# Product-key selection on VectorE spread over the slots: two lists a slot for each operation, each operation with its own count, ranks double-buffered

## The chip, the cores and the metric

The kernel runs on one core of one Trainium2 chip. The metric is the device time of one execution in microseconds (us). Five engines work side by side and wait for each other by semaphores: PE (TensorE matmul, its weight loads shown as PEld), DVE (VectorE), ACT (ScalarE), POOL (GpSimd) and SP (SyncE, used for the transfers at the start and the end).

## The reference, cut to what matters

A stack of six blocks works on an input of 8 sequences x 512 tokens x 128 channels: a gated expert block, attention, the expert block again, a product-key memory block, latent attention, and the product-key block again. The change lies in the product-key block (`_L1_ffn_ref`), which runs twice:

```python
h = (x @ W_in.T).reshape(B, T, H, HD)                     # 8 heads of 16
scores_a = einsum('bthd,hsd->bths', h, keys_a)            # 64 keys a head
scores_b = einsum('bthd,hsd->bths', h, keys_b)
top_a_s, top_a_i = top_k(scores_a, 16)
top_b_s, top_b_i = top_k(scores_b, 16)
prod_s = top_a_s[..., :, None] + top_b_s[..., None, :]    # 16 x 16 sums
top_scores, top_pos = top_k(prod_s_flat, 16)
weights = softmax(top_scores)                             # over the 16 chosen of 4096
expert_out = sigmoid(h . u) * sum(weights * expert_v[chosen])
out = layernorm(expert_out @ W_out.T) * ln_w + ln_b
```

## The kernel before, in words

The function is `peer_stage`, called for `peer_a` and `peer_b`. It doesn't gather experts. It finds for every token and head the threshold between rank 16 and rank 17 of the sums, then forms exp(score - threshold) for all 4096 experts, sets to zero what lies below 1 (that is, below the threshold), and multiplies by the expert table.

**The slots.** One call of `sequence` handles one sequence of 512 tokens in 128 slots (`for s in range(SLOTS)`), each with a pair of heads and a chunk of 128 experts. In a slot, PE's `sums` forms 128 x 1024 scores in one of three PSUM pairs (`DEPTH = 3`), ACT's `exponential` takes their exp to one of eight SBUF buffers, and a *masker* sets what lies below the threshold to zero. In every second (odd) slot PE's `mix` multiplies an older quad with the expert table (`MIX_LAG = 6` slots behind). `masker(p)` names the masker of a slot by a string that repeats: `D` is one instruction of DVE (L1608), `P` is two of POOL (L1686, L1689), and `A` is done by ACT and PE: ACT writes a Relu of the scores (L1867), PE subtracts it in PSUM one slot later (`lower`, L1728), and ACT takes the exp after that. In slots 21 to 118 the string is `PADAPDADPADDPDAD` (slot modulo 16), elsewhere `DADDDADD`. PE may form the scores of slot p only when the PSUM pair of slot p - 3 is free: after DVE's mask for a `D` slot, after the exp for a `P` slot, after the lowered exp for an `A` slot.

**The work ahead.** While a sequence runs through its slots (`main`), the same loop projects the one behind (`behind`) and finds the thresholds of the next (`ahead`). So there are 10 calls in a row with `ahead`, `main` and `behind` in various sets: the first has `ahead` alone (here called the lead-in), the next seven have `main` and `ahead`, then one has `main` without `ahead`, and the last only `behind`. The thresholds are found per tile of 128 tokens. Tile t begins in slot 21 + 24 t (`FIRST_TILE`, `PER_TILE`), and `at` counts slots from there:

- `key_scores` (PE, L1755, in its program order behind the `sums`, `lower` and `mix` of the slot): 8 of the 16 lists of 64 scores at `at` 0, the other 8 at `at` 9 (`HALF_AT`), both into the one PSUM bank `SIDE_BANK`; the next call waits until DVE has read that bank for the last time (`scores_used`).
- `find_tile` (DVE), for each half: 8 MAX8 (the 8 largest of a list, L1485) one slot later, 8 match-and-replace two slots after that (MATCH_VALUE_LOAD and MATCH_REPLACE8, L1490), 8 MAX8 for ranks 9 to 16 two slots after that (L1530). Each group of 8 is written out in one slot, right behind that slot's mask if it is a `D` slot.
- `candidates` (POOL, L1673, seven additions of the ranks in four slots, `at` 18 to 21), behind POOL's two mask instructions of the slot if it is a `P` slot.
- Heads (DVE): at `at` 25 two small instructions (L1535, L1537) and 8 MAX8, at 26 eight match-and-replace, at 28 eight MAX8.

A tile takes 32 slots and the next begins after 24, so that `at` 25 of a tile is `at` 1 of the next. The ranks lie in one buffer, `top`, so the first MAX8 of a tile waits until POOL has read those of the tile before (`cand_ready`). After the last tile, in slot 125 (`OFFSET`), DVE's `find_offset` makes the thresholds in a chain of 12 small instructions (L1549 to L1578). The waits inside DVE are on one count for everything (`Chain`).

The engines take instructions in their written order, which is the order of slots for each.

Of the kernel before, what the change touches and what calls it, by code (L numbers as in the profile page):

```python
# [22 lines left out]
P = 128  # L23
# [1284 lines left out]
def peer_stage(nc, name, x_all, psum, w):  # L1308
# [14 lines left out]
    with ExitStack() as ctx:  # L1323
# [15 lines left out]
        top = sb("top", [P, LISTS, TOPK])  # L1339
# [43 lines left out]
        top_ready = stage.sem("top_ready")  # L1383
        cand_ready = stage.sem("cand_ready")
# [74 lines left out]
        def sequence(seq, behind=True, main=True, ahead=True):  # L1459
# [17 lines left out]
            with nc.Block() as block:  # L1477

                @block.vector
                def _(dve):  # L1480
                    chain = Chain(dve, dve_step)

                    def largest(lists, target, source):
                        for n in lists:
                            chain.did(nc.vector.max(target(n), source(n)))  # L1485

                    def without(lists, target, found, source, read=None):

                        for n in lists:
                            last = nc.vector.match_replace(target(n), found(n), source(n), MASKED)  # L1490
                            if read is not None and n == lists[-1]:
                                last.then_inc(read, 1)
                            else:
                                chain.did(last)

                    def find_tile(t, at):
# [4 lines left out]
                        def rest_of(n):  # L1501
                            return rest[:, n, :]

                        def top_of(n, k):
                            return top[:, n, 8 * k:8 * k + 8]
# [4 lines left out]
                        def cand_of(h):  # L1510
                            return cand[:, h, 1:]

                        def cand_rest_of(h):
                            return cand_rest[:, h, 1:]


                        for half in range(2):
                            lists = range(half * HALF, (half + 1) * HALF)
                            if at == HALF_AT[half] + 1:
                                dve.wait_ge(scores_ready, 2 * t + half + 1)  # L1520
                                if t >= 1 and half == 0:
                                    dve.wait_ge(cand_ready, t)
                                largest(lists, lambda n: top_of(n, 0), score)
                            if at == HALF_AT[half] + 3:
                                chain.wait()
                                without(lists, rest_of, lambda n: top_of(n, 0), score, scores_used)
                            if at == HALF_AT[half] + 5:
                                dve.wait_ge(scores_used, 2 * t + half + 1)
                                for n in lists:
                                    nc.vector.max(top_of(n, 1), rest_of(n)).then_inc(top_ready, 1)  # L1530

                        heads = range(PK_HEADS)
                        if at == 25:
# [124 lines left out]
                def _(pool):  # L1658
                    def candidates(t, nth):


                        if nth == 0:
                            pool.wait_ge(top_ready, LISTS * (t + 1))
                            if t >= 1:
                                pool.wait_ge(cand_used, t)
# [507 lines left out]
```

## Time and profile before

| what | us |
|---|---|
| median of 3 runs | 5417.75 (5408.9 to 5429.46) |
| profiled execution, whole | 5401.13 |
| profiled execution, span | 5399.1 |
| around the span | 2.0 |
| ACT busy in the span | 3552.8 (66%) |
| PE busy in the span | 4655.3 (86%) |
| DVE busy in the span | 3428.1 (63%) |
| POOL busy in the span | 2567.5 (48%) |
| first instruction of `peer_a` (L1925, POOL) to the same of `peer_b` | 1511.64 to 3810.3 |

These are shares over six blocks with different limits. Only the two product-key blocks are touched; they hold `main` from about 1592 to 3085 us and the same again in `peer_b`, eight times some 187 us each. The granted clock of TensorE is 0.934 over the whole span.

### The profile page before, as it was taken

Reading aid. Unit: us, or ns where it says so; the run is one execution under the profiler, and the core shown is the slowest. Engines: PE = TensorE matmul, PEld = TensorE weight load, DVE = VectorE, ACT = ScalarE, POOL = GpSimd, SP = SyncE. Lnnn points to the kernel's source line nnn. Section 1 sums busy time; section 2 is a strip of 40 time slices with the busy share of each in tenths; the row PEclk is TensorE's granted clock in tenths of the full one; section 3 lists DMA queues with packets and bytes.
Section 4 is the critical chain, followed back from the end, with each engine's and each line's share of the span. In section 5 each row is a group of like instructions: output and inputs, shape, how many; then the busy total and the mean of one; then the engine's idle time right before and its main releaser. Section 6 shows DMA issues by size and latency. Waiting matters only on the chain. (4 is left out here: it accounts for less than half of the span.)

```text
span 5399.1 us, 78929 instructions
## 1 busy us (share of the span) xinstructions
PE 4655.3 (86%) x26284; PEld 1789.5 (33%) x26548; DVE 3428.1 (63%) x11708; ACT 3552.8 (66%) x5403; POOL 2567.5 (48%) x1706
## 2 busy tenths in 40 slices
PE   5889999997858888888988799999588888889887
PEld 3545555554522222222222144444222222222221
DVE  4756666665666766676767733333577766767677
ACT  2246666663229888888988733333298888889887
POOL 1143345541118558656856410000185586567564
PEclk9989999998979999999999978878699999999999
DMA  2000000000000000000000000000000000000000
GB/s 56 0 5 1 1 1 1 1 1 1 0 1 1 1 1 1 1 1 1 1 1 1 1 1 1 1 1 1 1 1 1 1 1 1 1 1 1 1 1 16
DMA packets 19121, 15.45 MB, mean 3 GB/s; under 512 B 6864, under 2 KB 17040, under 8 KB 18704
## 3 DMA queue, kind: packets, MB, share of 16 engines
q1 hardware_dynamic: 14160, 7.45, 0.5%
q8 instruction: 227, 3.72, 0.3%
q10 hardware_dynamic: 4544, 2.73, 0.2%
q14 instruction: 190, 1.56, 0.1%
HBM read 8.08 MB, written 2.10 MB: 2 GB/s over the span
## 5 line engine op out<-in xcount | busy, mean ns | idle before, releaser
L1852 ACT ACTIVATE peer_a_weight<-psum 128x1024 f32<-128x1024 f32 x1024 | 993.5, 1033 | 129.6 <-PE psum L1721 124.2
L1852 ACT ACTIVATE peer_b_weight<-psum 128x1024 f32<-128x1024 f32 x1024 | 993.6, 1033 | 128.0 <-PE psum L1721 122.6
L1608 DVE SCALAR_TENSOR_TENSOR peer_a_weight<-psum,peer_a_weight 128x1024 f32<-128x1024 f32 x574 | 688.9, 1218 | 389.6 <-ACT peer_a_weight L1852 387.5
L1608 DVE SCALAR_TENSOR_TENSOR peer_b_weight<-psum,peer_b_weight 128x1024 f32<-128x1024 f32 x574 | 688.8, 1218 | 388.5 <-ACT peer_b_weight L1852 386.3
L1721 PE MATMUL psum<-peer_a_split_t,table 128*128 128x512 bf16 x1923 | 565.9, 390 | 119.8 <-DVE peer_a_weight L1608 56.5
L1721 PE MATMUL psum<-peer_b_split_t,table 128*128 128x512 bf16 x1923 | 567.2, 390 | 117.9 <-DVE peer_b_weight L1608 54.9
L1686 POOL TENSOR_SCALAR peer_b_mask<-peer_b_weight 128x1024 bf16<-128x1024 f32 x184 | 509.2, 2768 | 167.4 <-ACT peer_b_weight L1852 157.3
L1686 POOL TENSOR_SCALAR peer_a_mask<-peer_a_weight 128x1024 bf16<-128x1024 f32 x184 | 509.2, 2767 | 167.3 <-ACT peer_a_weight L1852 157.2
L1743 PE MATMUL psum<-peer_a_weight,w_expert 128*32 128x512 f32 x4096 | 549.6, 612 | 10.0 <-DVE peer_a_weight L1608 9.3
L1743 PE MATMUL psum<-peer_b_weight,w_expert 128*32 128x512 f32 x4096 | 548.8, 611 | 10.0 <-DVE peer_b_weight L1608 9.3
L944 ACT ACTIVATE att_probs<-psum,att_neg_max 128x128 f32<-128x128 f32 (+3 forms) x512 | 270.9, 529 | 331.0 <-DVE att_neg_max L690 330.3
L1266 ACT ACTIVATE lat_probs_t<-psum 128x256 f32<-128x256 f32 (+3 forms) x512 | 196.1, 438 | 440.8 <-PE psum L1195 440.8
L690 DVE TENSOR_REDUCE att_neg_max<-psum 128x1 f32<-128x128 f32 (+3 forms) x512 | 249.5, 487 | 349.6 <-PE psum L875 347.4
L1085 DVE TENSOR_REDUCE lat_neg_max<-psum 128x2 f32<-128x256 f32 (+3 forms) x256 | 198.9, 818 | 426.9 <-PE psum L1172 426.9
L1689 POOL TENSOR_TENSOR peer_b_weight<-peer_b_weight,peer_b_mask 128x1024 f32<-128x1024 f32 x184 | 393.1, 2137 | 15.3
L1689 POOL TENSOR_TENSOR peer_a_weight<-peer_a_weight,peer_a_mask 128x1024 f32<-128x1024 f32 x184 | 393.1, 2137 | 15.3
L873 PE MATMUL psum<-att_xn_t,att_query_t 128*128 128x128 f32 (+3 forms) x1024 | 387.2, 460 | 3.5 <-ACT att_query_t L923 3.3
L1721 PEld LDWEIGHTS psum<-peer_a_split_t,table 128*128 128x128 bf16 x2048 | 154.9, 99 | 668.1 <-issue 237.8
L1721 PEld LDWEIGHTS psum<-peer_b_split_t,table 128*128 128x128 bf16 x2048 | 155.2, 99 | 666.5 <-issue 236.8
L1867 ACT ACTIVATE peer_b_below<-psum 128x1024 bf16<-128x1024 f32 x266 | 273.2, 1027 | 39.9 <-PE psum L1721 38.1
L1867 ACT ACTIVATE peer_a_below<-psum 128x1024 bf16<-128x1024 f32 x266 | 273.2, 1027 | 39.9 <-PE psum L1721 38.1
L1185 PE MATMUL psum<-lat_masked,lat_key_t 32*128 32x512 f32 (+3 forms) x1024 | 246.8, 574 | 16.9 <-ACT lat_probs_t L1266 16.1
(390 smaller groups left out, 7408.7 us busy)
## 6 DMA issues: line engine op xcount, KB each, us to landing
out<-x_all SPq DMA_DIRECT2D x1, 2048.0 KB, 8.7
w_V<-in_V ACTq DMA_DIRECT2D x1, 512.0 KB, 9.0
w_att_Wv<-in_att_Wv ACTq DMA_DIRECT2D x1, 512.0 KB, 7.5
w_K<-in_K SPq DMA_DIRECT2D x1, 512.0 KB, 7.2
w_keys_diag<-in_keys_diag ACTq DMA_DIRECT2D x1, 512.0 KB, 7.8
w_att_Wo<-in_att_Wo SPq DMA_DIRECT2D x1, 512.0 KB, 10.5
wq_t<-in_att_Wq_t ACTq DMA_DIRECT2D x1, 512.0 KB, 10.4
w_expert<-in_expert SPq DMA_DIRECT2D x1, 512.0 KB, 8.7
```

Of the source, the lines that this page charges most:

```text
L690: nc.vector.reduce_max(neg_max[:, s % RING:s % RING + 1], banks[SCORES[s % DEPTH]][:, 0:width(s)], AX_X, negate=True).then_inc(max_ready, 1)
L873: nc.tensor.matmul(bank[:, 0:width(s)], query_t[:, h % 2, i * P:(i + 1) * P], key_t[:, lane, 0:width(s)], start=True, stop=False)
L944: nc.scalar.activation(probs[:, s % RING, 0:width(s)], banks[SCORES[s % DEPTH]][:, 0:width(s)], ACT.Exp, bias=neg_max[:, s % RING:s % RING ...
L1085: nc.vector.reduce_max(neg_max[:, quad % 2, i, 2 * pair:2 * pair + 2], psum[:, 2 * pair:2 * pair + 2, 0:(i + 1) * P], AX_X, negate=True).t ...
L1185: nc.tensor.matmul(banks[TURNED_SCORES[v % DEPTH]][:, 0:(TILES - j) * P], key_t[rows, seq % 2, j * P:(j + 1) * P], masked[rows, quad % MAS ...
L1608: nc.vector.scalar_tensor_tensor(e, pair_banks(s), 0.0, e, ALU.is_ge, ALU.mult).then_inc(dve_weight, 1)
L1686: nc.gpsimd.tensor_scalar(mask[:], e, 1.0, None, ALU.is_ge).then_inc(pool_mask, 1)
L1689: nc.gpsimd.tensor_tensor(e, e, mask[:], ALU.mult).then_inc(pool_weight, 1)
L1721: last = nc.tensor.matmul(pair_banks(p)[:, k, :], w["table"][:, h + k, c, :], split_t[:, h + k, :], start=True, stop=True)
L1743: last = nc.tensor.matmul(banks[MIX_BANK][32 * k:32 * (k + 1), :], w["expert"][:, c, :], weight[:, p % RING, k % 2, :], start=(c == 0), st ...
L1852: nc.scalar.activation(weight[:, p % RING, :, :], pair_banks(p), ACT.Exp).then_inc(ready, 1)
L1867: nc.scalar.activation(below[:, nth % 2, :, :], pair_banks(s), ACT.Relu, scale=-STEEP).then_inc(below_ready, 1)
```

## The change

Nothing of the arithmetic changes, nor the number of MAX8 and match-and-replace instructions. Instead of 8 lists in one slot, each operation takes 2 lists a slot over four slots: MAX8 from `at` 1 (`FIND`), match-and-replace from 3 (`DROP`), the second MAX8 from 5 (`FIND_NEXT`), counted from the start of each half, and the same way for the heads at 28 to 31, 29 to 32 and 30 to 33. Each operation waits for its own count of its own list (`found`, `scores_used`, `top_ready`, `head_found`, `cand_used`, `best_ready`) instead of the common one. `top` becomes two buffers, chosen by `t % 2`, so that the first MAX8 of a tile waits for POOL's candidates of the tile before the last. The second half begins at `at` 11 instead of 9, POOL's candidates at 20 instead of 18, the heads at 28 instead of 25. Tiles begin every 22 slots instead of 24 and take 34 instead of 32. `find_offset` comes to slot 21 + 66 + 34 = 121 instead of 125. `LAST_TILE_END`, up to which the busy string of maskers holds, stays at slot 119.

```diff
-        top = sb("top", [P, LISTS, TOPK])
+        top = sb("top", [P, 2, LISTS, TOPK])
...
-        FIRST_TILE, PER_TILE, TILE_STEPS, HALF_AT = 21, 24, 32, (0, 9)
+        FIRST_TILE, PER_TILE, TILE_STEPS, HALF_AT = 21, 22, 34, (0, 11)
+        FIND, DROP, FIND_NEXT, CANDIDATES, HEADS_AT = 1, 3, 5, 20, 28
-        LAST_TILE_END = FIRST_TILE + (TILES - 1) * PER_TILE + 26
+        LAST_TILE_END = FIRST_TILE + (TILES - 1) * PER_TILE + 32
...
+                        def two(at, first, start=0):
+                            n = 2 * (at - first)
+                            return range(start + n, start + n + 2) if 0 <= n < HALF else ()
                         for half in range(2):
-                            lists = range(half * HALF, (half + 1) * HALF)
-                            if at == HALF_AT[half] + 1:
-                                dve.wait_ge(scores_ready, 2 * t + half + 1)
-                                if t >= 1 and half == 0:
-                                    dve.wait_ge(cand_ready, t)
-                                largest(lists, lambda n: top_of(n, 0), score)
-                            if at == HALF_AT[half] + 3:
-                                chain.wait()
-                                without(lists, rest_of, lambda n: top_of(n, 0), score, scores_used)
-                            if at == HALF_AT[half] + 5:
-                                dve.wait_ge(scores_used, 2 * t + half + 1)
-                                for n in lists:
-                                    nc.vector.max(top_of(n, 1), rest_of(n)).then_inc(top_ready, 1)
+                            since = at - HALF_AT[half]
+                            for n in two(since, FIND, half * HALF):
+                                if n == half * HALF:
+                                    dve.wait_ge(scores_ready, 2 * t + half + 1)
+                                if n == 0 and t >= 2:
+                                    dve.wait_ge(cand_ready, t - 1)
+                                nc.vector.max(top_of(n, 0), score(n)).then_inc(found, 1)
+                            for n in two(since, DROP, half * HALF):
+                                dve.wait_ge(found, LISTS * t + n + 1)
+                                if n == 0 and t >= 1:
+                                    dve.wait_ge(top_ready, LISTS * t)
+                                nc.vector.match_replace(rest_of(n), top_of(n, 0), score(n),
+                                                        MASKED).then_inc(scores_used, 1)
+                            for n in two(since, FIND_NEXT, half * HALF):
+                                dve.wait_ge(scores_used, LISTS * t + n + 1)
+                                nc.vector.max(top_of(n, 1), rest_of(n)).then_inc(top_ready, 1)
...
-                        if at == 25:
+                        if at == HEADS_AT:
                             dve.wait_ge(cand_ready, t + 1)
...
-                            largest(heads, lambda h: best_of(h, 0), cand_of)
-                        if at == 26:
-                            chain.wait()
-                            without(heads, cand_rest_of, lambda h: best_of(h, 0), cand_of, cand_used)
-                        if at == 28:
-                            dve.wait_ge(cand_used, t + 1)
-                            largest(heads, lambda h: best_of(h, 1), cand_rest_of)
+                        for h in two(at, HEADS_AT):
+                            nc.vector.max(best_of(h, 0), cand[:, h, 1:]).then_inc(head_found, 1)
+                        for h in two(at, HEADS_AT + 1):
+                            dve.wait_ge(head_found, PK_HEADS * t + h + 1)
+                            if h == 0 and t >= 1:
+                                dve.wait_ge(best_ready, PK_HEADS * t)
+                            nc.vector.match_replace(cand_rest[:, h, 1:], best_of(h, 0), cand[:, h, 1:],
+                                                    MASKED).then_inc(cand_used, 1)
+                        for h in two(at, HEADS_AT + 2):
+                            dve.wait_ge(cand_used, PK_HEADS * t + h + 1)
+                            nc.vector.max(best_of(h, 1), cand_rest[:, h, 1:]).then_inc(best_ready, 1)
...
-                            if 18 <= at < 18 + (len(ROW_LENS) + 1) // 2:
-                                candidates(t, at - 18)
+                            if CANDIDATES <= at < CANDIDATES + (len(ROW_LENS) + 1) // 2:
+                                candidates(t, at - CANDIDATES)
...
-                            pe.wait_ge(scores_used, n)
+                            pe.wait_ge(scores_used, HALF * n)
```

## Rows read from the trace of the kernel before

**Rows 1.** Costliest groups: busy us, mean ns, idle before them and its releaser

```profile
L1852 ACT ACTIVATE peer_a_weight<-psum 128x1024 f32<-128x1024 f32 x1024 | 993.5, 1033 | 129.6 <-PE psum L1721 124.2
...
L1608 DVE SCALAR_TENSOR_TENSOR peer_a_weight<-psum,peer_a_weight 128x1024 f32<-128x1024 f32 x574 | 688.9, 1218 | 389.6 <-ACT peer_a_weight L1852 387.5
```

**Rows 2.** Stretches: length, busy PE, PEld, DVE, ACT, POOL, clock: sequence; its slots 20-127

```profile
1779.00:1966.00 187.00, 162.70 (x910) 43.00 (x924) 134.19 (x512) 164.75 (x181) 128.84 (x80) 0.98 0.00 1
1810.00:1957.00 147.00, 131.78 (x721) 31.39 (x738) 105.56 (x456) 135.57 (x146) 125.66 (x78) 1.00 0.00 1
```

**Rows 3.** Waits of ACT and PE, 1810 to 1957: total us, times, longest

```profile
ACT peer_a_weight L1852 <- PE psum L1721: 5.4, 16, 0.4
ACT peer_a_below L1867 <- PE psum L1721: 5.3, 7, 1.1
...
PE psum L1728 <- ACT peer_a_below L1867: 9.1, 16, 0.9
PE psum L1721 <- DVE peer_a_weight L1608: 3.3, 8, 0.8
```

**Rows 4.** Timeline of DVE where tile 1 meets tile 2

```profile
1882.16 0.08 DVE L1490 MATCH_VALUE_LOAD peer_a_cand_rest<-peer_a_best,peer_a_cand 128x8 f32 x1
...
1885.19 0.98 DVE L1485 MAX8 peer_a_best<-peer_a_cand_rest 128x8 f32<-128x49 f32 x8
1886.09 1.20 DVE L1608 SCALAR_TENSOR_TENSOR peer_a_weight<-psum,peer_a_weight 128x1024 f32<-128x1024 f32 x1
```

**Rows 5.** Timeline of ACT, several stretches: start, duration, idle before

```profile
1827.19 1.02 ACT L1852 ACTIVATE peer_a_weight<-psum 128x1024 f32<-128x1024 f32 x1 [0.41 <-PE psum L1721]
...
1845.44 1.02 ACT L1867 ACTIVATE peer_a_below<-psum 128x1024 bf16<-128x1024 f32 x1 [0.86 <-PE psum L1721]
...
1856.60 1.02 ACT L1867 ACTIVATE peer_a_below<-psum 128x1024 bf16<-128x1024 f32 x1 [0.33 <-PE psum L1721]
1857.89 2.99 ACT L1852 ACTIVATE peer_a_weight<-psum 128x1024 f32<-128x1024 f32 x3 [0.27 <-PE psum L1721]
...
1872.09 1.94 ACT L1852 ACTIVATE peer_a_weight<-psum 128x1024 f32<-128x1024 f32 x2
...
1890.13 1.02 ACT L1867 ACTIVATE peer_a_below<-psum 128x1024 bf16<-128x1024 f32 x1 [1.12 <-PE psum L1721]
...
1904.36 1.02 ACT L1852 ACTIVATE peer_a_weight<-psum 128x1024 f32<-128x1024 f32 x1 [0.40 <-PE psum L1721]
```

**Rows 6.** Timeline of PE around key scores, and in slots 65, 66 and 87

```profile
1822.73 1.02 PE L1755 MATMUL psum<-w_keys_diag,peer_a_h_t 128*128 128x512 f32 x2
...
1825.01 0.60 PE L1728 MATMUL psum<-peer_a_below,w_minus_ident_bf 128*128 128x512 bf16 x2 [0.83 <-ACT peer_a_below L1867]
...
1843.85 1.12 PE L1755 MATMUL psum<-w_keys_diag,peer_a_h_t 128*128 128x512 f32 x2
...
1870.45 1.06 PE L1743 MATMUL psum<-peer_a_weight,w_expert 128*32 128x512 f32 x8
1871.45 0.61 PE L1721 MATMUL psum<-peer_a_split_t,table 128*128 128x512 bf16 x2
...
1902.19 0.60 PE L1728 MATMUL psum<-peer_a_below,w_minus_ident_bf 128*128 128x512 bf16 x2 [0.68 <-ACT peer_a_below L1867]
```

**Rows 7.** Timeline of POOL: mask of slot 40, candidates of tile 0

```profile
1839.04 2.77 POOL L1686 TENSOR_SCALAR peer_a_mask<-peer_a_weight 128x1024 bf16<-128x1024 f32 x1
1841.89 2.14 POOL L1689 TENSOR_TENSOR peer_a_weight<-peer_a_weight,peer_a_mask 128x1024 f32<-128x1024 f32 x1
1843.99 1.17 POOL L1673 TENSOR_TENSOR peer_a_cand<-peer_a_top 128x40 f32<-128x40 f32 x5
```

**Rows 8.** Waits of DVE in the lead-in of peer_a, 1511 to 1592

```profile
DVE peer_a_edge L1535 <- POOL peer_a_cand L1673: 7.6, 4, 1.9
...
DVE peer_a_top L1485 <- PE psum L1755: 3.4, 5, 1.6
```

**Rows 9.** Timeline of ACT at the end of a sequence

```profile
1960.57 0.58 ACT L1857 COPY peer_a_mixed<-psum 128x512 f32<-128x512 f32 x1 [3.33 <-PE psum L1743]
```

More of the change, by code:

```diff
@@ L1383, in peer_stage @@
         top_ready = stage.sem("top_ready")
+        found = stage.sem("found")
+        head_found = stage.sem("head_found")
+        best_ready = stage.sem("best_ready")
         cand_ready = stage.sem("cand_ready")
@@ L1481, in _ @@
                     chain = Chain(dve, dve_step)
-                    def largest(lists, target, source):
-                        for n in lists:
[L1485 to L1494, printed above, removed]
                     def find_tile(t, at):
@@ L1504, in top_of @@
                         def top_of(n, k):
-                            return top[:, n, 8 * k:8 * k + 8]
+                            return top[:, t % 2, n, 8 * k:8 * k + 8]
                         def best_of(h, k):
                             return best[:, t, h, 8 * k + 1:8 * k + 9]
[L1510 to L1514, printed above, removed]
+                        def two(at, first, start=0):
+                            n = 2 * (at - first)
+                            return range(start + n, start + n + 2) if 0 <= n < HALF else ()
@@ L1527, in find_tile @@
-                            if at == HALF_AT[half] + 5:
-                                dve.wait_ge(scores_used, 2 * t + half + 1)
-                                for n in lists:
-                                    nc.vector.max(top_of(n, 1), rest_of(n)).then_inc(top_ready, 1)
-                        heads = range(PK_HEADS)
-                        if at == 25:
+                            since = at - HALF_AT[half]
[5 more added lines that the diff above has]
+                                nc.vector.max(top_of(n, 0), score(n)).then_inc(found, 1)
@@ L1537, in find_tile @@
                             chain.did(nc.vector.tensor_copy(best[:, t, :, 0], cand[:, :, 0]))
-                            largest(heads, lambda h: best_of(h, 0), cand_of)
-                        if at == 26:
-                            chain.wait()
-                            without(heads, cand_rest_of, lambda h: best_of(h, 0), cand_of, cand_used)
-                        if at == 28:
-                            dve.wait_ge(cand_used, t + 1)
-                            largest(heads, lambda h: best_of(h, 1), cand_rest_of)
+                        for h in two(at, HEADS_AT):
[9 more added lines that the diff above has]
+                            nc.vector.max(best_of(h, 1), cand_rest[:, h, 1:]).then_inc(best_ready, 1)
                     def find_offset():
                         chain.wait()
+                        dve.wait_ge(best_ready, TILES * PK_HEADS)
                         chain.did(nc.vector.tensor_tensor(offset[:], best[:, :, :, TOPK - 1],
@@ L1664, in candidates @@
                             if t >= 1:
-                                pool.wait_ge(cand_used, t)
-                        lists = top[:].rearrange("p (h s) k -> p h s k", s=2)
+                                pool.wait_ge(cand_used, PK_HEADS * t)
+                        lists = top[:, t % 2, :, :].rearrange("p (h s) k -> p h s k", s=2)
                         a, b = lists[:, :, 0, :], lists[:, :, 1, :]
```

## The prediction

> **What bounds the kernel now.** I read the page first: the change touches only the two product-key blocks, so the shares over the whole span say nothing. In the groups by cost the reader is to see that ACT's exponential is the largest item and sat idle little before it, and that DVE's mask, the only large DVE item, waited 387.5 us for ACT in each block [rows 1]. DVE is the one that waits. Next come the busy times by stretch. In slots 20 to 127 of one sequence ACT is busy 135.57 of 147 us, PE 131.78, POOL 125.66 and DVE 105.56 [rows 2]. So ACT sets the pace, PE and POOL are close behind, and the work that the change spreads lies on the engine with the most room. TensorE's granted clock is 1.00 there, the level of 2.4 GHz, so no step below counts on it.
>
> What can be won in a slot is therefore ACT's idle time. The view of waits gives it: 5.4 + 5.3 = 10.7 us in these 108 slots, all for PE's scores. Why was PE late? The same view says: 9.1 us for ACT's own Relu, and only 3.3 us for DVE's masks, in 8 waits [rows 3]. So 3.3 us a sequence is about what DVE can be blamed for. There are 7 sequences with both main and ahead in a block, 14 in all, and 1 us in each is 14 us, or 0.26%. Faster or slower by under 0.5% (27 us) is about what a measurement of this kernel can't tell from no change.
>
> **Term 1, the spread on DVE.** The number of instructions stays. What goes is the bunch: where tile 1 meets tile 2, sixteen match-and-replace pairs run from 1882.16 to 1885.19, eight MAX8 behind them, and the next mask starts only at 1886.09 [rows 4]. That is 3.9 us without a mask in slots of some 1.4 us (187 us over 128 slots, the seam included). ACT pays later: its Relu of slot 78 waits 1.12 us. Where tile 0 meets tile 1 the pattern of maskers is kinder, and ACT loses 0.33 and 0.27 us [rows 5]; tile 2 to 3 has the same place in the pattern of 16. Together 1.12 + 2 x 0.60 = 2.3 us a sequence. After the change the worst slot has two MAX8 for heads, two pairs for heads, two pairs and two MAX8 for lists at once: by the 3.03 us for sixteen pairs a pair takes 0.19, by 0.90 us from 1885.19 to 1886.09 a MAX8 takes 0.11 [rows 4], so 4 x 0.19 + 4 x 0.11 = 1.2 us. Two such slots between masks still fit, as at most 7 of 16 slots hold a 1.22 us mask [rows 1] on DVE. I take all of 2.3 as won. Bounds: 0 (the gaps come back elsewhere) and the whole 3.3.
>
> The added waits, one for nearly each MAX8 and pair, I cost at nothing: each is for an instruction at least two places back on the same queue, and DVE starts such instructions without a gap today: the mask at 1886.09 carries a wait for ACT and starts before the last MAX8's 0.98 us are over [rows 4]. Bounds: 0, or 48 waits a tile with the 0.03 us that ACT needs behind a PE result (1872.06 to 1872.09, below): 4 x 48 x 0.03 = 5.8 us of DVE a sequence. DVE's room, 147 - 105.56 = 41 us [rows 2], covers that.
>
> **Term 2, PE's key scores move, too.** This is what the words of the change don't say. Each call takes PE 1.02 to 1.12 us [rows 6], some 1.06. What it costs ACT depends on the slot. Today the second halves stand in slots 30, 54, 78 and 102, all 14 or 6 modulo 16. There PE has to wait for a Relu anyway: behind the key scores of slot 30 it still sat 0.83 us idle before the lowering, against 0.68 us where there are no key scores (slot 87) [rows 6]. ACT's gap behind it (slot 32) is 0.41, the same as the 0.40 at slot 88 without them [rows 5]. So the call is free there. The first halves stand in 21, 45, 69 and 93, 5 or 13 modulo 16, behind a mix, and cost ACT 0.86 us (slot 46) [rows 5].
>
> With 22 slots a tile and the second half at 11, the second halves go to 32, 54, 76 and 98: modulo 16, places 0, 6, 12 and 2. Only 54 stays free. For slot 32 read its double in the pattern, slot 64: mix of slot 65 from 1870.45, scores of slot 66 from 1871.45 to 1872.06 [rows 6], and ACT's exponential of 66 at 1872.09 [rows 5]. PE is just in time, with 0.03 us to spare. Another 1.06 us of PE ahead of it is 1.06 us of ACT idle. For places 12 and 2 I lay the rows out in the same way and take 1.0 and 0.9, as estimates. Sum 2.9 us where it was nothing. The first halves go to 21, 43, 65 and 87: places 5 (as before), 11, 1 and 7. At 65 the same just-in-time rows give 1.06; at 87 the call joins the chain Relu, lowering, mix, scores that already leaves ACT 0.40 idle, and adds its full 1.06; at 43 I take 1.0. Against 3 x 0.86 that is 0.5 more. Term 2 is +3.4 us a sequence. Bounds: 0, as slot 30, and 3 x 1.12 + 3 x (1.12 - 0.86) = 4.1.
>
> **Term 3, the lead-in.** With `ahead` alone nothing hides DVE's waits. It waits 7.6 us in four for POOL's candidates and 3.4 us for key scores, 1.6 of them before the first list [rows 8]. With two rank buffers and the heads seven slots into the next tile, three of the four waits of 1.9 go. But in their place DVE meets the next key scores, behind six MAX8 instead of behind the heads. The waits that remain of the 3.4 are 1.8 over four; the largest, after eight MAX8, is about 1.0, and behind six it is about 1.3, three times. The small ones, 0.8 in all, go. So -5.7 + 3.9 - 0.8 = -2.6 us a block, -5 in all; bounds 0 and -13.
>
> **Term 4, the end of a sequence.** The offset chain moves from slot 125 to 121. ACT idles 3.33 us before the last copy [rows 9]; a mask of 1.22 [rows 1] and a mix of 1.06 [rows 6] is the least, so 1.0 could be won. The same chain now delays the masks of 122 to 124, behind which PE still has scores to make, which it hadn't after 125. I take 0; bounds -1.0 and +1.0 a sequence.
>
> **Term 5, POOL's candidates.** They move with the tile. In tile 0 the last addition falls into slot 44, behind POOL's mask there: slot 40's mask ends 1843.99 [rows 7], three parts of the candidates follow (estimate 1.6, from 1.17 for five additions and two larger ones), then 5 us of mask, then the last addition: about 1850.8. DVE comes to the heads at about 1850, and waits up to 1 us; the mask of slot 50 is next, and has that much room. I take 0; bound +1 us in tiles 0 and 2.
>
> **Sum.** (-2.3 + 3.4) x 14 = +15, and -5: +10 us. The profiled execution took 5401.13 us, 2.0 of them around the span, and lies 17 us under the median. On its own time the sum gives 5411; on the median of the runs, 5428.
>
> **The rivals.** *Faster: the bubbles go and nothing takes their place.* Then Term 2 costs nothing, as PE has 147 - 131.78 = 15 us idle [rows 2] to take the calls up: -2.3 x 14 - 5 = -37 us, 5380; with 3.3, 5366. For it speaks slot 30, against it the 0.86 at slot 46. The Trainium skill has the rule behind this rival: Perfetto Trace Analysis, section Optimizing Scalar/DVE Operations, says that where Scalar or Vector isn't saturated but makes bubbles on other engines, breaking up its instructions may let work finish sooner. By that rule alone the time would be 5380; the trace agrees that the bunch makes the 1.12 us bubble, and nothing in it shows yet what breaking it up does. Chance 0.22.
>
> *Slower: the gaps of DVE move instead of going.* Lists now stand in front of most masks, and PE is just in time at many places. If small delays give back what the bunch cost, Term 1 is 0: +3.4 x 14 - 5 = +43, 5460. The point from which it decides is a gain of 1.1: below that the sum passes 27 us. For it speaks that PE is ahead by only 0.03 us in places, against it DVE's 41 us of room. Chance 0.20, and 0.05 more for POOL's candidates being on the path in two tiles (+28 on the sum, 5456).
>
> *The change does nothing to ACT:* the waits for Relus, 9.1 of PE's idle [rows 3], stay, DVE's idle is only dealt out differently; 5413 by the lead-in alone. It falls in with my forecast, within 0.5%: chance 0.53 for both.
>
> **Numbers.** Predicted 5428. The range takes Term 1 at 3.3 with half of Term 2 for the low end, (-3.3 + 1.7) x 14 - 5 - 14 (Term 4) = -41, 5377; for the high end the slower rival, 5460. Forecast alone: 5395 to 5445. Faster 0.22, same 0.53, slower 0.25.
>
> **What would show it.** In the profile after: DVE's waits before the masks less lumpy, and PE's waits for DVE well under 3.3 us a sequence (Term 1). ACT gaps of about 1 us behind key scores in slots 32, 76 and 98, and 43, 65 and 87 (Term 2); if these are 0.4 or less, I am wrong, and the faster rival holds. POOL waits of DVE in the lead-in once instead of four times (Term 3). A gap of some 3.3 us still at the seam (Term 4). It is wrong, too, if DVE's heads wait for POOL inside the sequences by more than 1 us a tile.

## The result and the profile after

The change made the kernel slower by about half a per cent: 5446.46 us (5432.79 to 5456.28) against 5413.45 (5408.90 to 5430.25), medians of 13 runs each, a ratio of 1.0053 with a 95% interval of 1.0041 to 1.0064. The forecast of 5428 lies 18 us under that. It had "within 0.5%" as the likeliest case, and the result stands on the edge of that and of "slower". The prediction also took a difference of that size as one that a measurement of this kernel can't tell from none; with 13 runs of each it can.

The profiled execution of after has a span of 5445.7 us, 46.6 more than before's. Not all of that is the change: the stage between the two product-key blocks, which it doesn't touch, took 753.29 us against 734.94 and varied between 725 and 759 in the profiles of all the kernels below. The blocks tell more. From a block's first exponential to its last it is 1498.71 and 1498.55 us after, 1480.85 and 1479.65 before; the lead-in ahead of it is 79.13 and 79.49 after, 82.83 and 82.57 before.

The costliest group, answering to [rows 1]:

```profile
L1848 ACT ACTIVATE peer_a_weight<-psum 128x1024 f32<-128x1024 f32 x1024 | 994.1, 1031 | 158.8 <-PE psum L1717 155.1
```

The exponential itself got no dearer (1031 ns where it was 1033); it waits longer for PE's scores, 155.1 us where it was 124.2. Slots 20 to 127 of one sequence took 147 us [rows 2]; now 151:

```profile
1806.00:1957.00 151.00, 132.76 (x726) 32.76 (x742) 107.87 (x457) 135.81 (x148) 126.05 (x78) 0.99 0.00 1
```

ACT's work is the same (135.81 us against 135.57). The granted clock is 0.99 where it was 1.00: a little, but new. The waits of ACT and PE in that stretch (total us, times, longest), answering to [rows 3]:

```profile
ACT peer_a_weight L1848 <- PE psum L1717: 10.2, 20, 1.4
...
ACT peer_a_below L1863 <- PE psum L1717: 4.4, 4, 1.5
PE psum L1717 <- DVE peer_a_weight L1604: 3.7, 6, 1.9
```

ACT waits 14.6 us where it waited 10.7, and what the spread was to remove, PE's wait for masks, is 3.7 where it was 3.3, though 1.9 of it is a single wait at the end of the sequence. So I laid every sequence out by ACT's starts, slot by slot, and took the mean over the 14 sequences that are both main and ahead. This table is my own reading of the traces, the difference to before in us:

| between slots | 31-36 | 47-58 | 64-80 | 80-90 | 90-96 | 96-104 | 104-112 | 121 to next 0 | whole sequence |
|---|---|---|---|---|---|---|---|---|---|
| before, us | 7.07 | 15.70 | 23.26 | 12.94 | 8.81 | 11.16 | 10.27 | 20.92 | 190.13 |
| after | +2.13 | -0.42 | -0.23 | +0.71 | -0.74 | +0.38 | -0.24 | +1.10 | +2.70 |

The stretches left out agree with before to about 0.01 us, each as a whole; single slots in them gain or lose up to 0.9 us, which a slot near by takes back. 14 x 2.70 - 3.70 - 3.08 (the lead-ins) = +31 us, and the runs say 33. Two places hold the loss, slots 31 to 36 (2.13 x 14 = 30) and the end (1.10 x 14 = 15); all the others together gain 0.54 a sequence.

**Slot 32.** First before, then after, ACT's timeline (start, duration, operation, idle before):

```profile
1824.81 1.98 ACT L1852 ACTIVATE peer_a_weight<-psum 128x1024 f32<-128x1024 f32 x2
...
1831.88 2.88 ACT L1852 ACTIVATE peer_a_weight<-psum 128x1024 f32<-128x1024 f32 x3
```

```profile
1821.12 1.98 ACT L1848 ACTIVATE peer_a_weight<-psum 128x1024 f32<-128x1024 f32 x2
1824.23 1.02 ACT L1848 ACTIVATE peer_a_weight<-psum 128x1024 f32<-128x1024 f32 x1 [1.14 <-PE psum L1717]
1826.43 1.02 ACT L1863 ACTIVATE peer_a_below<-psum 128x1024 bf16<-128x1024 f32 x1 [1.18 <-PE psum L1717]
1827.97 1.94 ACT L1848 ACTIVATE peer_a_weight<-psum 128x1024 f32<-128x1024 f32 x2 [0.51 <-PE psum L1717]
...
1830.70 2.88 ACT L1848 ACTIVATE peer_a_weight<-psum 128x1024 f32<-128x1024 f32 x3
```

The same stretch takes 7.07 us before (1824.81 to 1831.88) and 9.58 after. PE's timeline there, after, answering to slot 30 in [rows 6]:

```profile
1821.32 0.61 PE L1724 MATMUL psum<-peer_a_below,w_minus_ident_bf 128*128 128x512 bf16 x2 [2.00 <-ACT peer_a_below L1863]
1821.86 1.37 PE L1739 MATMUL psum<-peer_a_weight,w_expert 128*32 128x512 f32 x8
1823.16 1.04 PE L1717 MATMUL psum<-peer_a_split_t,table 128*128 128x512 bf16 x2
1823.99 1.92 PE L1751 MATMUL psum<-w_keys_diag,peer_a_h_t 128*128 128x512 f32 x2
1825.69 0.70 PE L1717 MATMUL psum<-peer_a_split_t,table 128*128 128x512 bf16 x2
```

and the stretches (length, busy PE, PEld, DVE, ACT, POOL, granted clock) of after:

```profile
1816.00:1822.50 6.50, 4.31 (x29) 1.04 (x26) 4.91 (x20) 6.50 (x10) 6.33 (x5) 1.00 0.00 0
1822.50:1825.90 3.40, 3.40 (x9) 1.11 (x6) 0.94 (x1) 1.62 (x2) 2.40 (x2) 0.50 0.00 0
1825.90:1830.00 4.10, 3.93 (x26) 0.86 (x24) 1.34 (x3) 3.06 (x4) 4.02 (x2) 1.00 0.00 0
```

In the old layout the key scores of slot 30 filled PE's pause while ACT makes its three copies, and the pause ahead of the lowering was 0.83 us [rows 6]. With the call moved to slot 32 PE idles 2.00 us there, and then the granted clock is 0.50 for 3.4 us, the level of 1.2 GHz: in just those microseconds the chain of scores and key scores must run, and the same two matmuls of key scores take 1.92 us instead of 1.02. In 11 of the 14 sequences the clock falls like this and the stretch takes 9.4 to 9.6 us. In the other three it takes 7.93. There PE's pause is the same 2.00 us, but the clock stays at 1.00; PE's timeline of the fourth sequence, and its stretch:

```profile
2212.17 0.61 PE L1724 MATMUL psum<-peer_a_below,w_minus_ident_bf 128*128 128x512 bf16 x2 [2.00 <-ACT peer_a_below L1863]
...
2214.15 1.02 PE L1751 MATMUL psum<-w_keys_diag,peer_a_h_t 128*128 128x512 f32 x2
```

```profile
2212.00:2216.00 4.00, 3.83 (x23) 1.12 (x24) 2.31 (x6) 3.33 (x5) 3.66 (x3) 1.00 0.00 0
```

So the pause goes before the fall, but a pause of this length doesn't bring it every time. What else decides stays open.

**The end.** DVE after:

```profile
1948.44 0.21 DVE L1545 TENSOR_TENSOR peer_a_offset<-peer_a_best 128x32 f32<-128x32 f32 x1
...
1950.77 0.30 DVE L1574 TENSOR_TENSOR peer_a_split<-peer_a_offset_rest,peer_a_split 128x32 bf16<-128x32 f32 x1
1950.90 3.48 DVE L1604 SCALAR_TENSOR_TENSOR peer_a_weight<-psum,peer_a_weight 128x1024 f32<-128x1024 f32 x3
```

and ACT after, answering to [rows 9]:

```profile
1952.82 1.02 ACT L1863 ACTIVATE peer_a_below<-psum 128x1024 bf16<-128x1024 f32 x1 [1.46 <-PE psum L1717]
1954.35 2.86 ACT L1848 ACTIVATE peer_a_weight<-psum 128x1024 f32<-128x1024 f32 x3 [0.51 <-PE psum L1717]
1959.65 0.59 ACT L1853 COPY peer_a_mixed<-psum 128x512 f32<-128x512 f32 x1 [2.44 <-PE psum L1739]
```

The offset chain holds DVE from 1948.44 to 1950.90, three masks stand in a row behind it, and ACT loses 1.46 + 0.51 us ahead of the seam (where one sequence ends and the next begins), of which the seam's gap gives back 3.33 - 2.44 = 0.89. In 2 of the 14 sequences the clock falls in slot 124 too, behind PE's pause for the first of the three masks; their ends take some 1.8 us longer than the others.

### The profile page after: what moved, and what is told of

It is laid out like the page before. It is cut to its first block and busy times, and to the rows that moved or that the text cites. A ratio compares the mean times of both kernels' runs of the same rounds, so it can differ in the third digit from the quotient of the medians.

```text
span 5445.7 us, 79025 instructions
## 1 busy us (share of the span) xinstructions
PE 4678.7 (86%) x26284; PEld 1812.9 (33%) x26548; DVE 3433.0 (63%) x11708; ACT 3552.6 (65%) x5403; POOL 2571.3 (47%) x1706
## 5 line engine op out<-in xcount | busy, mean ns | idle before, releaser
L1848 ACT ACTIVATE peer_b_weight<-psum 128x1024 f32<-128x1024 f32 x1024 | 993.9, 1031 | 161.9 <-PE psum L1717 158.2
L1848 ACT ACTIVATE peer_a_weight<-psum 128x1024 f32<-128x1024 f32 x1024 | 994.1, 1031 | 158.8 <-PE psum L1717 155.1
```

What stands on the lines that cost most here:

```text
L1848: nc.scalar.activation(weight[:, p % RING, :, :], pair_banks(p), ACT.Exp).then_inc(ready, 1)
```

## The experiments

In the expectations, theory A puts the loss on the two places above, with the spread itself as a gain; the rivals put it on the spread lists, or on PE's time alone. The edits are to the changed kernel, for e6 and e7 to the kernel before. What the lead-ins and the table's sequences add up to for each kernel agrees with its ratio to within 9 us, except for e7 (below).

**e1, the spread alone**, in the old slots:

```diff
-        FIRST_TILE, PER_TILE, TILE_STEPS, HALF_AT = 21, 22, 34, (0, 11)
-        FIND, DROP, FIND_NEXT, CANDIDATES, HEADS_AT = 1, 3, 5, 20, 28
+        FIRST_TILE, PER_TILE, TILE_STEPS, HALF_AT = 21, 24, 32, (0, 9)
+        FIND, DROP, FIND_NEXT, CANDIDATES, HEADS_AT = 1, 3, 5, 18, 25
...
-        LAST_TILE_END = FIRST_TILE + (TILES - 1) * PER_TILE + 32
+        LAST_TILE_END = FIRST_TILE + (TILES - 1) * PER_TILE + 26
```

> The spread alone: two lists a slot, own counts and two rank buffers as in the change, but every slot as before (tiles every 24 slots, second half at 9, candidates at 18, offset in slot 125; heads from 25, two a slot). Theory A (the spread is worth Term 1, the loss comes from the moved key scores and the moved offset chain): the irregular ACT gaps of tiles 1 to 3 go, 2.3 us a sequence, 14 x 2.3 = 32 us faster, ratio about 0.994; no fall of the clock in slots 29 to 33. Theory B (the gaps of DVE move instead of going): 0 to 0.5 us a sequence, ratio 0.998 to 1.001.

Measured: 5419.83 against 5409.29, ratio 1.0021 (1.0009 to 1.0032). That lies above both forecasts (0.994, and 0.998 to 1.001). The spread alone wins nothing. Where the tiles meet it moved the sequence by -0.42, +0.35 and -0.42 us; at the end it cost 0.93, as the last heads now reach slot 123 just ahead of the offset chain; the lead-in grew by 2.3 and 2.9 us. ACT's timeline of e1 shows the gap where tile 1 meets tile 2:

```profile
1889.23 4.72 ACT L1848 ACTIVATE peer_a_weight<-psum 128x1024 f32<-128x1024 f32 x5 [0.35 <-PE psum L1717]
1895.29 1.02 ACT L1863 ACTIVATE peer_a_below<-psum 128x1024 bf16<-128x1024 f32 x1 [1.34 <-PE psum L1717]
```

It is 1.34 us, no smaller than the 1.12 of the bunch [rows 5]. DVE has room over the sequence, but not in these slots: three of four are masked by DVE, and with heads and lists between them the masks of slots 74, 75 and 77 come 0.8 to 1.7 us late. Theory A fell here: the spread isn't the gain that it took it for.

**e2, slot 32's key scores back in slot 30**, for tile 0 only:

```diff
+        def half_at(t):
+            return (0, 9) if t == 0 else HALF_AT
...
-                            since = at - HALF_AT[half]
+                            since = at - half_at(t)[half]
...
-                            if at in HALF_AT:
-                                key_scores(t, HALF_AT.index(at))
+                            if at in half_at(t):
+                                key_scores(t, half_at(t).index(at))
```

> The changed kernel with one call moved back: tile 0's second key scores in slot 30 instead of 32 (its MAX8 and match-and-replace two slots earlier). Theory A (a call in slot 30 keeps PE busy while ACT makes its three copies; without it PE stops for 2.0 us, the clock falls to 1.2 GHz and the chain of slots 31 to 33 runs at half speed): slots 31 to 36 fall from 9.21 us to the 7.07 of the kernel before, 2.1 us a sequence, 30 us in all against the changed kernel, ratio to the kernel before about 0.9995. Theory B (slots 31 to 36 are longer because the lists of tile 0 stand there two a slot): they stay above 8.5 us, ratio above 1.003.

Measured: 5421.31, ratio 1.0022 (1.0011 to 1.0032), where 0.9995 was expected. Slots 31 to 36 are back at 7.07 us in all 14 sequences, and the granted clock stays at 1.00 there. About three fifths of the loss goes by moving one call of PE, and the lists behind it, by two slots. That it isn't more lies at the end of the sequence, which now costs 1.55 us instead of 1.10: the clock falls in slots 124 and 125 in 8 of the 14 sequences, where it was 2 in after.

**e3, the offset chain back in slot 125:**

```diff
-        OFFSET = FIRST_TILE + (TILES - 1) * PER_TILE + TILE_STEPS
+        OFFSET = FIRST_TILE + (TILES - 1) * PER_TILE + TILE_STEPS + 4
```

> The changed kernel with the offset chain back in slot 125. Theory A (in slot 121 the chain delays masks behind which PE still has scores to make; the net price is what the segments show, +1.94 in slots 121 to 127 and -0.84 behind): 1.1 us a sequence, 15 us in all less than the changed kernel, ratio to the kernel before about 1.0025. Theory B (the heads of the last tile, now up to slot 120, delay those masks, wherever the chain stands): no gain, ratio 1.005.

Measured: 5412.56, ratio 1.0010 (1.0000 to 1.0019). The end of the sequence is as before, 1.10 us saved. It came out better than the 1.0025 expected. In this profile the clock fell at slot 32 in 7 sequences instead of 11, though PE's pause there is 1.99 us in all 14 (31 to 36 took 8.73 us on average), and at the end in none.

**e4, PE's pause filled with a second, useless call** of the same key scores in slot 30, the real one staying in 32. It separates the clock from the place: PE gets more work.

```diff
+                            if main and t == 0 and at == 9:
+                                pe.wait_ge(scores_used, HALF)
+                                nc.tensor.matmul(banks[SIDE_BANK], h_t[:, 0:P], w["keys_diag"][:, BANK:2 * BANK],
+                                                 start=True, stop=True)
```

> The changed kernel with work added: in slot 30 PE makes tile 0's second key scores once more into the same bank (nobody reads them), and again in slot 32 as the change has it. Theory A (the clock): PE no longer stops for 2.0 us, the clock stays at 2.4 GHz, slots 31 to 36 take 7.07 + 1.06 = 8.1 us instead of 9.21, so that one more matmul call makes the kernel about 1.1 x 14 = 15 us faster than the changed one, ratio to the kernel before about 1.0025. Theory B (it is the place of the call in the chain and PE's lack of reserve that cost 2.1): 9.2 us or more, ratio 1.005 or above.

Measured: 5432.01, ratio 1.0040 (1.0025 to 1.0054). Slots 31 to 36 take 7.93 us in every one of the 14 sequences. PE's timeline of e4:

```profile
1818.31 1.08 PE L1813 MATMUL psum<-w_keys_diag,peer_a_h_t 128*128 128x512 f32 x2
...
1820.90 0.60 PE L1724 MATMUL psum<-peer_a_below,w_minus_ident_bf 128*128 128x512 bf16 x2 [1.08 <-ACT peer_a_below L1867]
...
1822.87 1.02 PE L1751 MATMUL psum<-w_keys_diag,peer_a_h_t 128*128 128x512 f32 x2
```

and the granted clock of the stretch that holds slot 32:

```profile
1820.00:1824.00 4.00, 3.10 (x16) 0.96 (x16) 2.74 (x5) 3.60 (x4) 3.83 (x2) 1.00 0.00 0
```

The lowering waits 1.08 instead of 2.00 us, the clock stays at 1.00, the real call takes 1.02 instead of 1.92, and the stretch takes 1.28 us less than after's mean (9.21). What is left over before, 7.93 - 7.07 = 0.86, is the plain price of the call in slot 32. So the clock is 1.28 x 14 = 18 us of the loss in these slots, and this one added piece of work removes it there.

The kernel as a whole gained less than the 15 us that theory A expected: the intervals of its 1.0040 and of after's 1.0053 overlap, and a sequence is 0.58 us shorter, not 1.28. The end takes the rest: it costs 1.87 us instead of 1.10, as the clock falls in slots 124 and 125 in 9 of the 14 sequences. One of these falls:

```profile
2143.70:2147.00 3.30, 3.30 (x13) 0.74 (x6) 1.39 (x2) 1.64 (x2) 0.00 (x0) 0.50 0.00 0
```

With the offset chain in slot 125 (e3, e5) there is no such fall.

**e5, both repairs** (e2 and e3 together).

> The changed kernel with both repairs: tile 0's second key scores in slot 30 and the offset chain in slot 125. If the two costs are separate they add: a sequence takes 192.83 - 2.13 - 1.10 = 189.6 us against 190.13 before, 14 x 0.53 = 7 us faster, and the lead-ins some 3.6 us shorter each: 15 us faster than the kernel before, ratio about 0.997. If one of them hides the other (say, PE's clock at the seam decides both): 1.000 to 1.002.

Measured: 5409.66 against 5424.29, ratio 0.9972 (0.9958 to 0.9987). A sequence is 0.59 us shorter than before's, the lead-ins 3.4 us shorter on average. The two repairs save 3.29 us a sequence, about what e2 (1.48) and e3 (1.62) save alone, and no clock falls in either place. Without these two costs the change is a small gain.

**e6, the new slots with the old bunch:** the kernel before with two rank buffers and the tile's new timing.

```diff
-        FIRST_TILE, PER_TILE, TILE_STEPS, HALF_AT = 21, 24, 32, (0, 9)
+        FIRST_TILE, PER_TILE, TILE_STEPS, HALF_AT = 21, 22, 34, (0, 11)
...
+        top = sb("top", [P, 2, LISTS, TOPK])
...
-                        if at == 25:
+                        if at == 28:
```

> The slots of the change with the bunches of before: tiles every 22 slots, second half at 11, candidates at 20, heads at 28, offset in slot 121, two rank buffers, but eight lists in one slot and the heads in slots 28, 29 and 31. Theory A (the moved slots cost 3.2 us a sequence and the spread gives back 0.5): slots 31 to 36 take 9.2 us as in the changed kernel, slots 121 to 128 about 1 us more than before, ratio 1.006 to 1.008. Theory B (it is the spread that loses): ratio 1.002 or less.

Measured: 5442.58, ratio 1.0031 (1.0016 to 1.0046). The sequence is 2.01 us longer. Theory A's 9.2 us in slots 31 to 36 did not come: it is 7.93 in 12 of 14 sequences. PE's timeline of e6 shows what differs:

```profile
1824.01 1.04 PE L1723 MATMUL psum<-peer_a_split_t,table 128*128 128x512 bf16 x4 [0.45 <-DVE peer_a_weight L1610]
...
1826.73 0.61 PE L1730 MATMUL psum<-peer_a_below,w_minus_ident_bf 128*128 128x512 bf16 x2 [1.69 <-ACT peer_a_below L1869]
```

The bunch makes PE wait 0.45 us earlier, and the pause ahead of the lowering is 1.69 us, not 2.00. The pause is the same in all 14 sequences; the granted clock stays at 1.00 behind it in 12 and falls in two, where the stretch takes 9.45. So in these profiles the fall came more often with the spread (11 of 14 in after, 7 in e3) than without it (2 of 14); that masks which come in time let PE run ahead, to stand still longer in one piece, is how I read these rows, and isn't shown. In the new slots the spread is worth -0.98 us where the tiles meet (e6 against after, slots 47 to 112), and gives 1.05 back at the clock and 0.86 at the end.

**e7, the kernel before with its key scores in kinder slots** (first halves 22, 46, 70, 94, second 30, 54, 78, 102):

```diff
-        FIRST_TILE, PER_TILE, TILE_STEPS, HALF_AT = 21, 24, 32, (0, 9)
+        FIRST_TILE, PER_TILE, TILE_STEPS, HALF_AT = 22, 24, 31, (0, 8)
-        LAST_TILE_END = FIRST_TILE + (TILES - 1) * PER_TILE + 26
+        LAST_TILE_END = FIRST_TILE + (TILES - 1) * PER_TILE + 25
...
-                busy = ahead and FIRST_TILE <= p < LAST_TILE_END
+                busy = ahead and FIRST_TILE - 1 <= p < LAST_TILE_END
```

> The kernel before with all its tiles one slot later and the second half at 8 instead of 9, so that the second key scores stay in slots 30, 54, 78 and 102 and the first go to 22, 46, 70 and 94: all eight in places 6 and 14 of the pattern, where PE waits for a Relu anyway. Nothing else moves but DVE's and POOL's lists by a slot; the offset chain stays in 125. Theory A (the place of the call sets its cost): the four ACT gaps of 0.86 to 0.92 us go, 3.5 us a sequence, 48 us in all, ratio about 0.991. Theory B (PE has no reserve, and the call costs its 1.06 us wherever it stands): ratio 0.998 to 1.002.

Measured: 5458.28, ratio 1.0069 (1.0051 to 1.0086): missed by far. The gaps behind the key scores did go (-0.58, -0.37 and -0.74 us in tiles 0, 1 and 3). But slots 64 to 80 got 3.18 us longer. DVE's timeline of e7 there, and ACT's:

```profile
1882.90 1.78 DVE L1535 TENSOR_TENSOR peer_a_edge<-peer_a_cand 128x8 f32<-128x8 f32 x1
...
1889.65 0.21 DVE L1490 MATCH_REPLACE8 peer_a_rest<-peer_a_top,psum 128x64 f32<-128x64 f32 x1
1889.78 1.21 DVE L1608 SCALAR_TENSOR_TENSOR peer_a_weight<-psum,peer_a_weight 128x1024 f32<-128x1024 f32 x1
```

```profile
1891.70 1.02 ACT L1852 ACTIVATE peer_a_weight<-psum 128x1024 f32<-128x1024 f32 x1 [3.05 <-PE psum L1721]
1894.53 1.02 ACT L1867 ACTIVATE peer_a_below<-psum 128x1024 bf16<-128x1024 f32 x1 [1.81 <-PE psum L1721]
```

Moved by one slot, heads and lists fall between the same two masks: 1882.90 to 1889.78 is 6.9 us without a mask, where it was 3.9 [rows 4]. Of these 3.0 us more, 1.6 are the first instruction alone, which took 1.78 us instead of 0.16 (see the last section). Behind the late masks PE stands for 3.58 us, and then its clock falls; PE's timeline and the stretch:

```profile
1891.05 0.61 PE L1721 MATMUL psum<-peer_a_split_t,table 128*128 128x512 bf16 x2 [3.58 <-DVE peer_a_weight L1608]
```

```profile
1891.55:1894.90 3.35, 3.35 (x12) 1.00 (x12) 3.35 (x14) 1.39 (x2) 3.27 (x2) 0.50 0.00 0
```

It falls there in all 14 sequences. So the 3.18 us are the price of the bunch in this place, of its slow first instruction and of the clock together; no run parts them. The bunch has no fixed price; it has one at each place. (The profile's sequences make 51 us of it, the runs 37; the difference stays open.)

**e8, one rank buffer:**

```diff
-                            return top[:, t % 2, n, 8 * k:8 * k + 8]
+                            return top[:, 0, n, 8 * k:8 * k + 8]
...
-                                if n == 0 and t >= 2:
-                                    dve.wait_ge(cand_ready, t - 1)
+                                if n == 0 and t >= 1:
+                                    dve.wait_ge(cand_ready, t)
```

> The changed kernel with one rank buffer instead of two, so that a tile's first MAX8 waits for POOL's candidates of the tile before. Theory A (the two buffers are what lets tiles overlap: heads come after the next tile's lists): DVE stands in slots 44, 66 and 88 until POOL has made the candidates some 3 to 5 us later, masks behind it are late by that, 5 us a sequence and more, ratio 1.015 to 1.03. Theory B (the second buffer only matters in the lead-in): 3 to 6 us a block there, ratio within 0.002 of the changed kernel's 1.0053.

Measured: 5595.92, ratio 1.0329 (1.0305 to 1.0352), more than theory A's 1.03. DVE's waits in one sequence of e8:

```profile
DVE peer_a_top L1513 <- POOL peer_a_cand L1669: 16.9, 3, 7.5
```

With tiles 22 slots apart POOL's last addition stands behind one of its masks when the next lists are due. In the new timing the second buffer is needed; what it is worth in the old one, no run measured.

**e9, spread and kinder slots together:**

```diff
-        FIRST_TILE, PER_TILE, TILE_STEPS, HALF_AT = 21, 22, 34, (0, 11)
-        FIND, DROP, FIND_NEXT, CANDIDATES, HEADS_AT = 1, 3, 5, 20, 28
+        FIRST_TILE, PER_TILE, TILE_STEPS, HALF_AT = 22, 24, 32, (0, 8)
+        FIND, DROP, FIND_NEXT, CANDIDATES = 1, 3, 5, 17
...
+        LAST_TILE_END = FIRST_TILE + (TILES - 1) * PER_TILE + 25
+        OFFSET = 125
...
+            HEADS_AT = 23 if main else 26
...
+                busy = ahead and FIRST_TILE - 1 <= p < LAST_TILE_END
```

> Both halves of what the runs before showed, in one kernel: all eight key scores in places 6 and 14 of the pattern (tiles from slot 22, every 24 slots, second half at 8), two lists a slot with own counts and two rank buffers, candidates at 17, heads from 23 (from 26 in the lead-in), offset chain in slot 125. Theory A (cheap places for the calls and a spread are worth having together; the eight lists in one slot were what made the run with the free slots slow): the gaps behind the first key scores go (about 0.6, 0.4, 0.9 and 0.7 us in tiles 0 to 3) and the meeting of tiles 1 and 2 is no worse than before, 2 to 2.5 us a sequence, 28 to 35 us, ratio 0.993 to 0.995. Theory B (with the call out of the way DVE's local load where tiles 1 and 2 meet, in places 10 to 13, is the bound however it is spread): slots 64 to 80 longer by 1 us or more, ratio 0.998 to 1.002.

Measured: 5369.51 (5365.63 to 5371.80) against 5415.67, ratio 0.9909 (0.9890 to 0.9929). It beats both kernels. A sequence is 3.00 us shorter than before's: the gaps of the key scores are gone as in e7, and slots 64 to 80, which e7 made 3.18 us longer, are 0.84 us shorter, with no fall of the clock. The waits of 147 us of one sequence:

```profile
ACT peer_a_weight L1849 <- PE psum L1718: 6.9, 19, 1.0
...
PE psum L1718 <- DVE peer_a_weight L1605: 0.8, 2, 0.4
ACT peer_a_below L1864 <- PE psum L1718: 0.7, 1, 0.7
```

ACT waits 7.6 us for PE where before waited 10.7, and PE 0.8 for masks where it was 3.3 [rows 3]. Beside e1, which has the spread in the old slots, a sequence is 3.58 us shorter: so much the kinder slots are worth once the lists are spread. How much of the difference to e7 is the spread's own isn't shown, as the heads also begin two slots earlier here (23 instead of 25), and their first instruction takes 0.49 us where it took e7 1.78.

## Why the prediction missed its size

The sum was +10 us, the measured difference 33. Term 2's own parts (1.06 + 1.0 + 0.9 and 0.5) make 3.5 and not 3.4, which is 1 us on the sum, and the lower end of its "forecast alone", 5395, is not 0.5% below the median of before, which is 5391. By its own steps:

- **Term 1, the spread (-2.3 us a sequence): mis-sized.** Alone in the old slots it is worth 0.49 where the tiles meet (e1), in the new slots 0.98 (e6 against after). The step that failed is "Two such slots between masks still fit": I counted DVE's room over the whole pattern, and where three of four slots are masked by DVE it has none. PE's waits for DVE were to fall well under 3.3; they are 3.7, and 1.8 without the one at the end. The Trainium skill, Perfetto Trace Analysis, section Optimizing Scalar/DVE Operations, says breaking up an unsaturated engine's instructions may let work finish sooner; here a bunch of instructions was broken up, not an instruction. e1's 1.0021 against before disagrees; e9's 0.9909 beside e7's 1.0069 agrees as far as it goes, as these two differ in the heads' slots, too. What decides is where the pieces then fall.
- **Term 2, the key scores (+3.4).** The mechanism was right: ACT's gaps behind them are 0.73 us in slot 44, 0.98 in 66, 0.81 in 78, 1.35 in 88 (0.40 of it as before) and 0.34 in 98. With the old bunch the whole move costs 1.52 (e6's table without its end), less than half of the 3.4: the first halves only replace gaps of 0.86 by like ones, slot 98 costs 0.38 for an estimated 0.9, and the gap at 78 takes the place of the bunch's 1.12. Terms 1 and 2 were each too large and cancelled, which is luck: without slot 32 the prediction has them at about 0, and outside slots 31 to 36 and the end they made -0.54 a sequence.
- **Slot 32, within Term 2 (1.06): the step that missed most.** Its own price is 0.86 (e4, e6). But "TensorE's granted clock is 1.00 there, so no step below counts on it" took the clock of before as given, when the step moved just the work that kept PE busy. It cost 2.13 on average, 1.28 x 14 = 18 us a kernel more than without the fall. The row with the 0.83 us of idle [rows 6] was read for what the call costs there, not for what its absence would leave. I had no rival for the clock.
- **Term 4, the offset chain (0, bounds 1.0 each way).** +1.10, just past its upper bound: 15 us. The cost was named, three masks behind the chain, and the even value between the bounds was the wrong choice: the spread put the last heads into the slots just ahead of the chain, too. With the old heads and the chain in 121 the end costs 0.24 (e6); with the spread and the chain in 125, 0.01 (e3). About 0.25 of the 1.10 is the clock, which fell there in 2 of 14 sequences (1.8 x 2 / 14).
- **Term 3, the lead-in (-2.6 a block).** -3.70 and -3.08. As said there, one wait for POOL stays of four (1.9 us), and the waits for key scores grow (7.2 us, where it was 3.4 [rows 8]):

```profile
DVE peer_a_top L1513 <- PE psum L1751: 7.2, 5, 1.6
...
DVE peer_a_edge L1526 <- POOL peer_a_cand L1669: 1.9, 1, 1.9
```

- **Term 5, POOL's candidates (0).** DVE's heads of tile 0 wait 0.74 us, under the 1 us forecast, and slots 47 to 58 are no longer for it.

The slower rival named the right sign and a part of the cause: delays did come where PE is just in time. But it took Term 1 as nothing over the whole sequence, with the loss spread out; in fact two places lose 45 us a kernel, and the rest gains.

## What to carry to other kernels

Before moving a call, ask of the row it leaves: how long does its engine now stand still, and what runs right behind that pause? Room on an engine counts slot by slot between its due instructions, not over a sequence; spreading work only pays where those slots have it. And test the move of each engine's calls apart: here spread alone (1.0021) and kinder slots alone (1.0069) both lost, and the two together, with the heads two slots earlier, won 0.9%. And count a fall of the clock over many sequences before you put a price on it: the same pause brought it in some of them and not in others.

## What was not expected of the hardware

Work added to PE made a stretch shorter: e4's useless call takes 1.08 us of PE, no clock falls to 0.50 behind it, and slots 31 to 36 take 1.28 us less than in after. Ahead of the same lowering the pauses were 0.83 (before) and 1.08 us (e4) with no fall in 14 sequences, 1.69 us (e6) with a fall in 2, 1.99 us (e3) with one in 7, and 2.00 us (after) with one in 11. The saving didn't stay whole: with no fall at slot 32 and the offset chain in 121 (e2, e4) more sequences had one at the end.

A DVE instruction of 128x8 took up to eleven times as long, depending on which POOL instruction ran beside it and since when. The edge maximum of DVE where tile 1 meets tile 2 took 0.16 us before, beside POOL's TENSOR_SCALAR; in e7, a little later in the sequence, 1.78 us, from 1882.90 (its row stands above), beside POOL's TENSOR_TENSOR. DVE and POOL of before, and POOL of e7:

```profile
1878.87 0.16 DVE L1535 TENSOR_TENSOR peer_a_edge<-peer_a_cand 128x8 f32<-128x8 f32 x1
```

```profile
1877.79 2.77 POOL L1686 TENSOR_SCALAR peer_a_mask<-peer_a_weight 128x1024 bf16<-128x1024 f32 x1
```

```profile
1882.52 2.13 POOL L1689 TENSOR_TENSOR peer_a_weight<-peer_a_weight,peer_a_mask 128x1024 f32<-128x1024 f32 x1
```

It ends with POOL's instruction (1884.68 and 1884.65), as if it had stood behind it. In after the edge of tile 1 does the same; DVE, then POOL:

```profile
1880.66 1.03 DVE L1526 TENSOR_TENSOR peer_a_edge<-peer_a_cand 128x8 f32<-128x8 f32 x1
```

```profile
1879.52 2.14 POOL L1685 TENSOR_TENSOR peer_a_weight<-peer_a_weight,peer_a_mask 128x1024 f32<-128x1024 f32 x1
```

In all 14 sequences of after and of e7 this edge ends 0.03 us behind POOL's TENSOR_TENSOR. Beside a TENSOR_SCALAR it ends some 1.07 us after that instruction's start, though POOL goes on to 2.77 us: the edge takes 0.43 us when it begins 0.64 us into it (tiles 0 and 2 of before), 1.00 when it begins 0.06 us into it (tile 0 of after), and 0.16 when it begins later than that, as in the row above. Why a TENSOR_SCALAR delays it for a part of its time only stays open. The Trainium skill, SBUF — State Buffer, section Who interferes with whom, says that a DVE instruction with two SBUF inputs contends with a GpSimd instruction that reads SBUF; the edge has two such inputs, both POOL instructions read SBUF, and these rows agree that they contend. No run here measured it by itself.
